# Edge masks on GpSimd, six row buffers in the source sums, and node stages with their rounds written out

**Profiler page.** One profiled execution on the slowest core, in us unless ns is written; L12 is line 12 of the kernel. 1 busy time (PEld: TensorE's weight loads), 2 busy tenths in 40 slices (PEclk: granted clock), 3 DMA queues, 4 the chain that ended last, 5 costly groups with the idle time before them and its releaser, 6 DMA issues. The chain is left out here.

```text
span 6642.7 us, 150929 instructions
## 1 busy us (share of the span) xinstructions
PE 5047.8 (76%) x39221; PEld 4303.0 (65%) x39221; DVE 4856.8 (73%) x18003; ACT 2142.9 (32%) x5377; POOL 3571.5 (54%) x3508
## 2 busy tenths in 40 slices
PE   4999899545555557777777529669999999999664
PEld 3777777334444444666666415469999999999553
DVE  6888888465555543777777558769999999999665
ACT  1000000200000001000000019658888888888100
POOL 3777777167777750777777200036666666666100
PEclk8999999766666666999999865589999999999898
DMA  2333333122222220222222123234444444444353
GB/s 76 86 88 88 84 88 88 23 50 63 62 62 63 63 42 14 66 66 66 66 66 66 26 72 92 68 100 129 127 129 128 128 129 128 128 129 128 109 154 96
DMA packets 405008, 571.25 MB, mean 86 GB/s; under 512 B 110481, under 2 KB 246218, under 8 KB 404830
## 3 DMA queue, kind: packets, MB, share of 16 engines
q1 hardware_dynamic: 244766, 287.21, 15.9%
q0 software_dynamic: 143872, 255.90, 15.0%
q10 hardware_dynamic: 16320, 27.59, 1.2%
HBM read 497.49 MB, written 72.78 MB: 86 GB/s over the span
## 5 line engine op out<-in xcount | busy, mean ns | idle before, releaser
L574 POOL DMA_INDIRECT e_rows<-table_dram,e_idx x1632 | 1595.2, 977 | 552.3 <-issue 514.9
L2014 POOL DMA_INDIRECT message_rows_dram<-x_row,x_pidx x816 | 845.8, 1037 | 691.0 <-ACT x_row L2108 491.0
L787 POOL DMA_INDIRECT e_rows<-table_dram,e_idx x816 | 823.0, 1009 | 248.4 <-issue 239.0
L2071 PE MATMUL bank<-x_w,x_hid 128*128 128x128 f32 x6528 | 832.0, 276 | 5.8 <-ACT x_hid L2116 5.8
L830 PE MATMUL bank<-e_rows,e_hot 128*128 128x160 f32 x1632 | 440.5, 440 | 512.7 <-DMA e_rows<-table_dram,e_idx 254.2
L2071 PEld LDWEIGHTS bank<-x_w,x_hid 128*128 128x128 f32 x6528 | 811.5, 192 | 24.9 <-ACT x_hid L2116 6.3
L644 PE MATMUL bank<-e_hot,e_prod_v 128*96 128x96 f32 x4896 | 788.4, 271 | 0.0
L594 ACT ACTIVATE e_hid<-bank 128x256 f32<-128x256 f32 x408 | 156.4, 383 | 1940.9 <-PE bank L617 1936.0
L639 PE MATMUL bank<-e_hot,e_prod_s 128*128 128x128 f32 x3264 | 717.0, 302 | 69.8 <-DVE l_acc_x L707 44.4
L830 PEld LDWEIGHTS bank<-e_rows,e_hot 128*128 128x128 f32 x1632 | 370.5, 289 | 550.4 <-issue 272.6
L686 DVE TENSOR_TENSOR e_prod_s<-bank,e_rows 128x128 f32<-128x128 f32 x1632 | 460.2, 282 | 358.3 <-DMA e_rows<-table_dram,e_idx 357.4
(11 more groups left out here) (397 smaller groups left out, 9823.6 us busy)
## 6 DMA issues: line engine op xcount, KB each, us to landing
x_ea<-in_attr64T SPq DMA_DIRECT2D x408, 128.0 KB
x_scaled<-attn_rows_dram SPq DMA_DIRECT2D x408, 128.0 KB
e_rows<-table_dram,e_idx POOLq DMA_INDIRECT x2448, 2.6
a_row<-message_rows_dram ACTq DMA_DIRECT2D x204, 132.0 KB, 3.0
a_row<-message_rows_dram SPq DMA_DIRECT2D x204, 132.0 KB, 2.6
e_attr<-in_attr64T SPq DMA_DIRECT2D x408, 64.0 KB
g_wide<-low_rows_dram SPq DMA_DIRECT2D x204, 128.0 KB, 2.9
x_attn_wide<-attn_rows_dram SPq DMA_DIRECT2D x408, 64.0 KB
```

The costliest lines, as they stand in the source:

```text
L574: nc.gpsimd.indirect_dma_start(rows[:, k.h4, j, :], None, t.table, bass.IndirectOffsetOnAxis(ap=idx[:, k.h4, j:j + 1], axis=0)).then_inc(r ...
L787: nc.gpsimd.indirect_dma_start(rows[:, k.h4, j, :], None, t.table, bass.IndirectOffsetOnAxis(ap=idx[:, k.h4, j:j + 1], axis=0)).then_inc(r ...
L2014: nc.gpsimd.indirect_dma_start(a.rows, bass.IndirectOffsetOnAxis(ap=pidx[:, k.h2, j:j + 1], axis=0), row[:, k.h2, j, :], None).then_inc(se ...
L2071: nc.tensor.matmul(o[:, s * O:(s + 1) * O], hid[:, s, c, e], w2[:, s, c, :], start=(j % 2 == 0 and s == 0 and c == 0), stop=False, skip_gr ...
```

**Old kernel.**

| what | value |
|---|---|
| median of 3 runs | 6641.29 us (6635.3 to 6641.85) |
| profiled execution's own time, and its span | 6644.46 us, 6642.7 us |
| busy share of the span: TensorE, VectorE, GpSimd, ScalarE | 76%, 73%, 54%, 32% |
| source sums, stretch 6300 to 6500 us: busy share of TensorE, VectorE | 65%, 63% to 64% |
| the same stretch: DMA share, rate, granted TensorE clock | 0.50, 154 GB/s, 1.00 |
| edge masks, VectorE's lines L1518 to L1540 in sum | 21 us |
| layer 1's last product, stretch 2460 to 2520 us: TensorE busy | 57.05 of 60 us |

**Reference program.**

```python
# fourth layer (row = source, col = destination of an edge)
logits = leaky_relu(concat(xn[col], xn[row]) @ w_att + b_att)
def direction(mask, ...):
    attn = masked_softmax(logits, mask)
    h = block(block(attn * concat(xn[col], edge_attr), ...), ...)
    return segment_sum(where(mask, h, 0), row, n)
flow = concat(direction(row > col, ...), direction(row < col, ...))
x = concat(block(flow, node_w, ...) + block(xn, self_w, ...), x_split)
```

**Modification.** The four row buffers of the source sums become six, with loops of 12 groups instead of 4. A group's rows come in one transfer on SyncE's queue; ScalarE's queue carries none of them. The edge masks, index casts and their stores move from a block of their own to GpSimd, in the block of the attention nodes; VectorE makes the integer operations there at its start, and three operations for the keys in a small block behind it. The index loads stand in SyncE's queue ahead of the weights. The rounds of the node stages are written out instead of looped, with two copies of `sT` and `vT`, and the first half of the next round's products ahead of a round's second part. In layer 1 the products with 64 rows have 96, zero rows included.

```diff
+UF, FI, RF = 12, NG // 12, 6
 # flow_sums
-            row = core.sb("a3_row", [P, 4, TG, ROW], F32, ectx)
-            rel = core.sb("a3_rel", [P, 4, TG], F32, ectx)
-            hot = core.sb("a3_hot", [P, 4, TG, 2 * AWIN], F32, ectx)
+            row = core.sb("a3_row", [P, RF, TG, ROW], F32, ectx)
+            rel = core.sb("a3_rel", [P, RF, TG], F32, ectx)
+            hot = core.sb("a3_hot", [P, RF, TG, 2 * AWIN], F32, ectx)
...
-                    sp.wait_ge(S["sums"], k.back4)
-                    sp.dma_start(row[0:64, k.h4, :, :].rearrange("p j c -> p (j c)"),
-                                 rows[k.span(1), 0:64].rearrange("a p f -> (a p) f")).then_inc(in_[k.h4], 16)
+                    sp.wait_ge(S["sums"], k.back6)
+                    sp.dma_start(row[0:P, k.h6, :, :].rearrange("p j c -> p (j c)"),
+                                 rows[k.span(1), 0:P].rearrange("a p f -> (a p) f")).then_inc(in_[k.h6], 16)
...
-            @block.scalar
-            def _(act):
-                def step(at):
-                    k = at(0)
-
-                    act.wait_ge(S["sums"], k.back4)
-                    act.dma_start(row[64:P, k.h4, :, :].rearrange("p j c -> p (j c)"),
-                                  rows[k.span(1), 64:P].rearrange("a p f -> (a p) f")).then_inc(in_[k.h4], 16)
 # attention_nodes
+            @block.gpsimd
+            def _(pool):
+                edge_masks(nc, pool, a, m)
+                pool.wait_ge(m.stored, 112)
...
             @block.vector
             def _(dve):
+                index_bits(nc, dve, m)
...
             def _(sp):
+                load_masks(sp, ins, m)
                 for dst, src in loads:
                     sp.dma_start(dst, src).then_inc(S["w"], 16)
...
+        with nc.Block() as block:
+            @block.vector
+            def _(dve):
+                edge_keys(nc, linker(dve, s_keys), a, m)
 # edge_masks, now on GpSimd
+    pool.wait_ge(m.loaded, 64)
+    link(g.tensor_copy(m.rowsF[:], m.rowsI[:]))
+    link(tt(m.gap[:], m.rowsF[:, 0, :], m.rowsF[:, 1, :], ALU.subtract))
+    link(ts(m.maskF[:, 0, :], m.gap[:], 0.0, None, ALU.is_lt))
+    link(ts(m.maskF[:, 1, :], m.gap[:], 0.0, None, ALU.is_gt))
+    link(g.tensor_copy(m.maskB[:], m.maskF[:]))
+    pool.wait_ge(m.bits, 3)
+    link(g.tensor_copy(m.lowB[:], m.low[:]))
...
+    link(g.tensor_copy(a.high[:], m.ints[:]))
+    link(g.memset(a.meta[:], 0.0))
...
 # finish_gated; finish_product alike
+                mix(0, 0)
+                mix(0, 1)
+                for i in range(NI):
+                    if i + 1 < NI:
+                        mix(i + 1, 0)
+                    turn(i)
+                    if i + 1 < NI:
+                        mix(i + 1, 1)
```

More of the change, by code:

```diff
@@ L135, in span, with __init__, landed, run_flow @@
         return ds(self.at * size + offset, width)
+UF, FI, RF = 12, NG // 12, 6
+class FlowGroup:
+    def __init__(self, eng, i, c, base=0):
+        static = isinstance(i, int) and isinstance(base, int)
+        hold = (lambda v: v) if static else eng.snap
+        self.at = i * UF + c
+        self.n = hold((base + i) * UF + c)
+        self.h2, self.h6 = c % 2, c % RF
+        self.turn = (base + i) * (UF // RF) + c // RF
+        self.done, self.prev, self.back2, self.back4, self.back6 = (
+            self.n + k for k in (RF + 1, RF, RF - 1, RF - 3, RF - 5))
+        self.fixed = isinstance(i, int)
+    def landed(self, k):
+        return self.turn * (16 * k) + 16 * k
+    def span(self, size):
+        if self.fixed:
+            return slice(self.at * size, self.at * size + size)
+        return ds(self.at * size, size)
+def run_flow(eng, step, ahead, behind, base):
+    def of(i, k, whole):
+        groups = {}
+        def at(d):
+            if d not in groups:
+                groups[d] = FlowGroup(eng, i, k + d, base) if whole or 0 <= k + d < NG else None
+            return groups[d]
+        return at
+    count = (NG - ahead - behind) // UF
+    for k in range(-ahead, behind):
+        step(of(0, k, False))
+    with eng.Fori(0, count) as i:
+        for u in range(UF):
+            step(of(i, behind + u, True))
+    for k in range(behind + UF * count, NG + behind):
+        step(of(0, k, False))
 def run(eng, step, ahead=0, behind=0, base=0):
@@ L950, in _, with mix @@
             def _(pe):
[L951 to L966, removed]
+                def mix(i, q):
+                    c = slice(i * NB * P + q * half, i * NB * P + q * half + half)
+                    if i:
+                        pe.wait_ge(S["mixed_copied"], (i - 1) * 2 + q + 1)
+                    nc.tensor.matmul(s_ps[q][0:srows, 0:half], weights[:, 0, 0:srows], acc.A[:, 0, c], start=True,
+                                     stop=False)
+                    nc.tensor.matmul(s_ps[q][0:srows, 0:half], weights[0:96, 1, 0:srows], acc.C[:, c],
+                                     start=False, stop=True)
+                    terms = [(weights[:, 2 + k, :], acc.A[:, k, c]) for k in range(3)]
+                    terms.append((weights[0:96, 5, :], acc.B[:, c]))
+                    if not rot:
+                        terms += [(weights[0:96, 6 + k, :], acc.X[:, k, c]) for k in range(3)]
+                    for m, (a, b) in enumerate(terms):
+                        last = nc.tensor.matmul(v_ps[q][0:96, 0:half], a, b, start=m == 0,
+                                                stop=m == len(terms) - 1)
@@ L967, in _, with turn @@
                     last.then_inc(S["mixed"], 1)
-                    pe.wait_ge(S["mixed_copied"], i + 2)
+                def turn(i):
+                    pe.wait_ge(S["mixed_copied"], i * 2 + 2)
                     pe.wait_ge(S["pre"], i + 1)
                     for u in range(NB):
-                        nc.tensor.transpose(out[u][:, 0:srows], sT[0:srows, u * P:(u + 1) * P],
+                        nc.tensor.transpose(out[u][:, 0:srows], sT[0:srows, i % 2, u * P:(u + 1) * P],
                                             t.ident[0:srows, 0:srows])
-                        last = nc.tensor.transpose(out[u][:, 96:192], vT[:, u * P:(u + 1) * P], t.ident[0:96, 0:96])
+                        last = nc.tensor.transpose(out[u][:, 96:192], vT[:, i % 2, u * P:(u + 1) * P],
+                                                   t.ident[0:96, 0:96])
@@ L975, in _, with copies @@
                     last.then_inc(S["turned"], 1)
+                mix(0, 0)
[6 more added lines that the diff above has]
+                        mix(i + 1, 1)
             @block.scalar
             def _(act):
[L979 to L982, removed]
+                def copies(i):
@@ L983, in _ @@
                     for q in range(2):
-                        nc.scalar.copy(sT[0:srows, q * half:(q + 1) * half], s_ps[q][0:srows, 0:half])
-                        last = nc.scalar.copy(vT[:, q * half:(q + 1) * half], v_ps[q][0:96, 0:half])
-                    last.then_inc(S["mixed_copied"], 1)
+                        act.wait_ge(S["mixed"], i * 2 + q + 1)
+                        if i > 1 and q == 0:
+                            act.wait_ge(S["turned"], i - 1)
+                        nc.scalar.copy(sT[0:srows, i % 2, q * half:(q + 1) * half], s_ps[q][0:srows, 0:half])
@@ L987, in _ @@
+                        nc.scalar.copy(vT[:, i % 2, q * half:(q + 1) * half],
+                                       v_ps[q][0:96, 0:half]).then_inc(S["mixed_copied"], 1)
+                for i in range(NI):
+                    copies(i)
                     if not rot:
@@ L1075, in finish_product @@
     nc = core.nc
-    S = {n: core.sem(f"{name}_{n}") for n in ("mixed", "mixed_copied", "out", "tmp", "used")}
+    S = {n: core.sem(f"{name}_{n}") for n in ("mixed", "mixed_copied", "out", "tmp", "used", "spare_rows")}
     with ExitStack() as ctx:
         sb = lambda n, s, d=F32: core.sb(f"{name}_{n}", s, d, ctx)
-        sT = sb("sT", [64, NB * P])
-        vT = sb("vT", [96, NB * P])
+        sT = sb("sT", [96, 2, NB * P])
+        vT = sb("vT", [96, 2, NB * P])
         tmp = sb("tmp", [P, NB, D])
@@ L1089, in _, with mix @@
         def _(pe):
[L1090 to L1103, removed]
+            def mix(i, q):
+                c = slice(i * NB * P + q * half, i * NB * P + q * half + half)
+                if i:
+                    pe.wait_ge(S["mixed_copied"], (i - 1) * 2 + q + 1)
+                terms = [(weights[0:96, 5 + k, :], acc.V[:, 1 + k, c]) for k in range(3)]
+                terms.append((weights[0:96, 0, :], acc.S[:, 0, c]))
+                for m, (a, b) in enumerate(terms):
+                    nc.tensor.matmul(s_ps[q][0:96, 0:half], a, b, start=m == 0, stop=m == len(terms) - 1)
+                terms = [(weights[0:96, 1 + k, :], acc.S[:, 1 + k, c]) for k in range(3)]
+                terms.append((weights[0:96, 4, :], acc.V[:, 0, c]))
+                terms += [(weights[0:96, 8 + k, :], acc.V[:, 1 + k, c]) for k in range(3)]
+                for m, (a, b) in enumerate(terms):
```

(165 more changed lines are left out.)

23 lines of the change are left out of this document (11 added, 12 removed).

**Outcome.** New time over old: 0.9711, so faster.

The changed kernel took 6446.4 us (median of 4 runs, 6436.77 to 6456.97) against 6638.6 us before (median of 4); the ratio is 0.9711, with a 95% interval of 0.9691 to 0.973. That is 192 us less. The profiled execution took 6453.27 us, with a span of 6451.5 us.

The account below looks back on a forecast made before the run. The prediction took latency over four buffers, not bandwidth, to bind the source sums. In a serial program, savings of 59 (sums) + 24 (masks) + 15 (nodes) = 98 us gave 6543 us, range 6500 to 6600 us.

Parts of the forecast that it names:

- Layer 1's end: Node stages: layer 1 already 95% busy on TensorE, so no gain named; layers 0 and 2 carry the 15 us.
- Source sums: All 204 groups: latency over four buffers binds; with six, VectorE sets the pace at 1.47 us a group, 59 us saved.
- the 1.20 us for VectorE's three instructions: Source sums: VectorE's cost a group, summed as 0.684 + 0.287 + 0.229 us.
- The gap of 0.26 us before a group: Source sums: shortest gap read before a relative index, taken for the window's register load and the loop.
- The way to a slower kernel: One queue lands a group every 2.0 us, sums 49 us more; masks delay nodes 30 us; about 6665 us; slower 0.03.
- Edge masks: Stage of about 38 us hidden on GpSimd under the attention nodes, less what comes back; net 24 us saved.
- The costs: Edge masks, coming back: key operations 4 us, a block about 2 us, weights behind 1.7 MB of index loads about 8 us.
- the stage taken away: Edge masks: VectorE lines 21 us behind 9.9 us of waiting for index loads; with the stores about 38 us.
- Ends of layers 0 and 2: Node stages: double buffers hide most of TensorE's waits, 7.4 us before layer 2's turns, about as long between rounds; together 15 us.

**Why the prediction was right on the side and wrong by half in size.**

The forecast was 6543 us, 98 us faster; the kernel became 192 us faster, at 6446.4 us. The source sums gave 77.8 us of that, with six buffers instead of four as the main cause (49.8 us when they alone are undone); the end of layer 1 gave 54.0 us, the edge masks 38.7 us, and the ends of layers 0 and 2 together 17.3 us. The main cause of what was missed is the end of layer 1, where the forecast saw nothing to gain and 54 us came.

**Layer 1's end: the step that failed.** The prediction took this stage as already 95% busy on TensorE and so gave it no gain. Busy was read as work at peak, although the row that was read, 57.05 of 60 us busy, also has a granted clock of 0.64. In the kernel before, TensorE was busy for 119.9 of the stage's 130.0 us, but at a granted clock of 0.68; in the changed one the same products were busy for 72.7 us at 0.97. As an estimate from these rows, which takes it that all of the time scales with the clock, 130.0 x (1 - 0.68) = 41.6 us of the stage went to the lower clock before and 76.0 x (1 - 0.97) = 2.3 us after, so that the clock gave some 39 of the 54 us and the removed stalls and waits the other 15.

What made the difference was a part of the diff that the prediction never priced: zero rows, which bring the products of 64 rows to 96. With the 64 rows put back alone into the changed kernel, the stage took 105.3 us, at a clock of 0.79; with the 96 rows alone in the kernel before, it took 93.7 us instead of 130.0, at 0.86. More rows cost nothing in themselves: six products of 64 rows took 1.77 us at full clock, six of 96 rows 1.78 us. A pair of one 64-row and one 96-row product took 0.75 us at full clock, a pair of two 96-row products 0.45 us: TensorE stalls when the row count changes between those two. Not every change does this. In layer 2's end of the kernel before, products of 128 and 96 rows follow one another every 0.27 us at full clock, across the change too:

```profile
3740.66 1.78 PE L965 MATMUL bank<-l_acc_a,w_post 128*96 x6
3742.28 0.70 PE L965 MATMUL bank<-l_acc_b,w_post 96*96 x2
```

The Trainium skill, "TensorEngine Tiling (Array Packing)", section Tiling Modes, lists configurations with tiles of 64 rows beside those with 128 and says that changing the tiling mode drains TensorE. The trace agrees in that a change between 64 and 96 rows costs 0.3 us a pair and one between 128 and 96 nothing that shows; that the products of 64 rows are run in such a mode is inferred, not shown.

The stalls also bring the clock down: with the row counts alone changed, it went from 0.68 to 0.86, and from 0.97 to 0.79. In the kernel before, the clock fell to 1.2 GHz 2.6 us into the first round's mixed pairs, which follow a wait of 1.48 us for ScalarE's copies, and stayed there for 17 us although TensorE was listed as busy for all of them. With 96 rows and overlapped rounds it rose 4.0 us into the stage and held at 2.4 GHz until TensorE's last product. The Trainium skill, "TensorE: Matmul & The Clock Gate", Part 1, says that the array's clock is throttled by default and that activity releases it. The granted clocks of the four variants (0.68, 0.79, 0.86, 0.97) agree, since the variants run the same 320 products and differ in what interrupts them. The rounds do the rest: with 96 rows, writing them out with two copies and overlapping them brought 93.7 to 76.0 us, of which the overlap alone is 6.6 us, as a run that put back the order showed.

**Source sums: right mechanism, pace mis-sized.** The prediction said that latency over four buffers binds and that with six VectorE sets the pace, at 1.47 us a group, for 59 us. (Its terms of 1.20 and 0.26 us make 1.46; the slip is worth 2 us.) The stage fell by 77.8 us. With four buffers put back into the changed kernel, it took 369.4 instead of 319.6 us and VectorE waited 99 us for landings again. The pace was 1.41 us in the stretch that was read and 1.39 us from the first group to the last. The mis-sized term is the 1.20 us for VectorE's three instructions: it was a sum of single durations, while they overlap and keep it busy for only 1.11 us, which over 204 groups is 18 of the 19 us that were missed. The gap of 0.26 us before a group came out right, but partly by luck. It was read in a kernel whose loops turn every four groups; in the changed kernel it is mostly 0.20 to 0.35 us and 0.77 us where the loop turns, every 12 groups, and only the mean is 0.27 us. The way to a slower kernel, one queue that cannot carry the groups, did not come: it carried 194 GB/s, and a 264 KB transfer landed as soon as the slower of two halves. Two halves on two queues gave the same 319.7 us with six buffers, and 20.9 us more than one transfer with four.

**Edge masks: net 24 us forecast, 38.7 us measured.** GpSimd's part was hidden, as forecast: it ended 20 us before the last node round. The costs came out near: the node rounds end 8.9 us later, counted from the end of the statistics (8 forecast), and the keys with their block cost 4.8 us (6 forecast). The first of them came by another path, though. TensorE's first transpose, which was to wait for weights behind the index loads, now waits for ScalarE's first activations, and these start only after VectorE, with its integer operations in front, has waited 13.6 us for the index loads; the weights had landed 0.6 us before these ended. The term that was mis-sized is the stage taken away. It was put at 38 us, and 52.4 us went: after VectorE's last mask the kernel before stood 19.3 us for seven stores, the landing of the last one and the end of the block, for which the forecast had allowed about 7 us. This is read from the two traces; no run took it apart.

**Ends of layers 0 and 2: right.** Overlapped rounds were to save about 15 us; the two stages fell by 8.9 and 8.4 us, and the turns' wait for ScalarE fell from 7.5 to 0.8 us in layer 0 and from 7.4 to 0.8 us in layer 2. ScalarE also loaded a function table ten times in layer 0's looped rounds, 1.28 us each, and once in the written-out ones; layer 2's end has no such load and gained almost as much. This too is read from the two traces alone.

**What to carry to other kernels.**

Read TensorE's busy share together with the granted clock of the same stretch: 95% busy at a clock of 0.64 is not a floor. Where products of 64 and of 96 rows alternate, price the change of row count and its effect on the clock, and try zero rows, which here took 36 us off a 130 us stage by themselves. Before adding up durations for an engine that will set the pace, take its busy time by stretch, since its instructions overlap; and count the stores and the end of a block as part of the stage that goes away.

**What the runs showed of the hardware that was not expected.**

- In the first products of a round, TensorE's weight loads stood idle for 0.47 us before a change between 64 and 96 rows at full clock, against about 0.1 us between equal counts (8.5 us over 80 loads); at half clock it was 0.92 against 0.25 us. A pair of the second products took 0.75 instead of 0.45 us at full clock.
- A change between 128 and 96 rows, and in layer 2's transposes one between 65 and 96 rows (a pair every 0.15 us at full clock), shows no such stand.
- With the row counts mixed, TensorE was listed as busy from the stage's start and ran at 1.2 GHz for 12.8 us (14.3 us with overlapped rounds); with 96 rows throughout it reached 2.4 GHz after 4.0 us of the same products (3.8 us with the written-out rounds in order, 5.0 us with looped ones).
- A transfer of 264 KB on one queue landed 2.7 us after its issue with four buffers in turn, no later than two transfers of 132 KB on two queues (2.6 and 3.0 us). With six buffers it was 3.0 us, against 2.6 and 3.1 us.
